# Reordering the first units of a fused attention and expert kernel: turned probabilities, a weight piece and two conditionings moved

## The diff under test

Four lists are reordered; no instruction is added or dropped.

- The splitting of the turned probabilities of units 0, 1 and 2 is moved ahead, by up to one unit: on ScalarE (`pT_high`) and for units 0 and 2 on VectorE (`pT_low`) too.
- The last steps of batch 1's conditioning (`y`, `yhi`, `y_low`) move from the middle of unit 5 to the end of unit 4.
- On GpSimd the weight pieces ("qk", 1, 2), ("v", 1, 1) and ("qk", 1, 3) go ahead of ("o", 0, 0).
- The conditioning of batch 2 starts in unit 5 or 6 instead of 3, and its pieces lie closer together up to unit 8; from unit 9 on it is as before.

```diff
@@ -52,8 +52,8 @@
 COND_DVE, COND_ACT, COND_POOL = (13, 13), (9, 7), (5, 5)
 
 COND_DVE_AT = {
-    1: (("xd", 0, "M"), ("xn", 0, "E"), ("gd", 1, "M"), ("gn", 2, "V"), ("den", 3, "M"), ("r0", 3, "V"), ("r1", 4, "M"), ("y", 5, "M")),
-    2: (("min", 3, "E"), ("xd", 5, "M"), ("xn", 6, "V"), ("gd", 7, "M"), ("gn", 7, "V"), ("den", 9, "V"), ("r0", 10, "M"), ("r1", 11, "M"), ("y", 12, "V")),
+    1: (("xd", 0, "M"), ("xn", 0, "E"), ("gd", 1, "M"), ("gn", 2, "V"), ("den", 3, "M"), ("r0", 3, "V"), ("r1", 4, "M"), ("y", 4, "E")),
+    2: (("min", 6, "M"), ("xd", 6, "M"), ("xn", 7, "M"), ("gd", 7, "V"), ("gn", 8, "V"), ("den", 9, "V"), ("r0", 10, "M"), ("r1", 11, "M"), ("y", 12, "V")),
     3: (("min", 11, "M"), ("xd", 12, "M"), ("xn", 14, "M"), ("gd", 15, "M"), ("gn", 16, "M"), ("den", 17, "M"), ("r0", 18, "M"), ("r1", 19, "M"), ("y", 20, "M")),
     4: (("min", 19, "M"), ("xd", 20, "M"), ("xn", 22, "M"), ("gd", 23, "V"), ("gn", 24, "M"), ("den", 24, "E"), ("r0", 26, "M"), ("r1", 27, "M"), ("y", 28, "M")),
     5: (("min", 27, "E"), ("xd", 29, "M"), ("xn", 30, "M"), ("gd", 31, "V"), ("gn", 32, "E"), ("den", 33, "M"), ("r0", 34, "M"), ("r1", 35, "M"), ("y", 36, "V")),
@@ -61,8 +61,8 @@
     7: (("min", 43, "E"), ("xd", 45, "M"), ("xn", 47, "V"), ("gd", 47, "V"), ("gn", 48, "M"), ("den", 48, "V"), ("r0", 50, "M"), ("r1", 51, "M"), ("y", 53, "V")),
 }
 COND_ACT_AT = {
-    1: (("sxd", 0, "E"), ("sxn", 2, "M"), ("e1", 2, "E"), ("yhi", 5, "M")),
-    2: (("exps", 3, "M"), ("sxd", 6, "M"), ("sxn", 6, "E"), ("e1", 8, "E"), ("yhi", 12, "E")),
+    1: (("sxd", 0, "E"), ("sxn", 2, "M"), ("e1", 2, "E"), ("yhi", 4, "E")),
+    2: (("exps", 5, "E"), ("sxd", 6, "E"), ("sxn", 7, "E"), ("e1", 8, "E"), ("yhi", 12, "E")),
     3: (("exps", 11, "M"), ("sxd", 13, "E"), ("sxn", 14, "E"), ("e1", 16, "M"), ("yhi", 20, "E")),
     4: (("exps", 19, "M"), ("sxd", 21, "E"), ("sxn", 22, "E")),
     5: (("exps", 27, "E"), ("sxd", 30, "M"), ("sxn", 31, "E")),
@@ -70,8 +70,8 @@
     7: (("exps", 43, "E"), ("sxd", 47, "M"), ("sxn", 47, "E")),
 }
 COND_POOL_AT = {
-    1: (("clamp", 0, "M"), ("den", 0, "E"), ("eukv", 2, "E"), ("num", 2, "E"), ("y_low", 5, "M")),
-    2: (("ekv", 3, "E"), ("clamp", 6, "M"), ("den", 7, "E"), ("eukv", 9, "M"), ("num", 11, "M"), ("y_low", 13, "M")),
+    1: (("clamp", 0, "M"), ("den", 0, "E"), ("eukv", 2, "E"), ("num", 2, "E"), ("y_low", 4, "E")),
+    2: (("ekv", 6, "M"), ("clamp", 6, "E"), ("den", 8, "M"), ("eukv", 9, "M"), ("num", 11, "M"), ("y_low", 13, "M")),
     3: (("ekv", 12, "E"), ("clamp", 15, "E"), ("den", 16, "M"), ("eukv", 16, "M"), ("num", 18, "M"), ("y_low", 21, "M")),
     4: (("ekv", 20, "E"), ("clamp", 23, "E"), ("den", 23, "E"), ("eukv", 25, "M"), ("num", 25, "E")),
     5: (("ekv", 28, "M"), ("clamp", 30, "M"), ("den", 32, "M"), ("eukv", 32, "E"), ("num", 32, "E")),
@@ -115,14 +115,14 @@
     ("o", 4, 1, 57, "E"),
 )
 REFILL_POOL = (
-    ("o", 0, 0, 2, "E"),
-    ("o", 0, 1, 6, "E"),
     ("qk", 1, 0, 0, "M"),
     ("qk", 1, 1, 0, "M"),
     ("v", 1, 0, 0, "M"),
     ("qk", 1, 2, 3, "M"),
     ("v", 1, 1, 3, "M"),
     ("qk", 1, 3, 3, "E"),
+    ("o", 0, 0, 3, "E"),
+    ("o", 0, 1, 6, "E"),
     ("o", 1, 0, 9, "M"),
     ("o", 1, 1, 10, "M"),
     ("qk", 2, 0, 26, "M"),
@@ -718,19 +718,25 @@
         do(-1, "E")
         for u in range(UNITS):
             i, h = u // GH, u % GH
-            if u >= 2:
+            if u > 4:
                 pT_high(u - 2)
             exps(u)
+            if u == 1:
+                pT_high(0)
             if 1 <= h <= TT and i > 0:
                 v_high(i, h - 1)
             do(u, "M")
             if u + 2 < UNITS:
                 qk_high(u + 2)
+            if u == 3:
+                pT_high(2)
             if u >= 3:
                 z_high(u - 3)
             shares(u)
             if u < TT:
                 v_high(0, u)
+            if u == 2:
+                pT_high(1)
             do(u, "E")
         pT_high(62)
         z_high(61)
@@ -1021,9 +1027,11 @@
             maxima(u)
             if 1 <= u <= TT:
                 v_low(0, u - 1)
-            if u >= 2:
+            if u == 3 or u > 4:
                 pT_low(u - 2)
             do(u, "M")
+            if u == 1:
+                pT_low(0)
             reciprocals(u)
             do(u, "V")
             i, h = u // GH, u % GH
@@ -1031,6 +1039,8 @@
                 v_low(i, h - 1)
             if u + 2 < UNITS:
                 qk_low(u + 2)
+            if u == 3:
+                pT_low(2)
             if u >= 3:
                 z_low(u - 3)
             do(u, "E")
```

## What the kernel has to compute

```python
# conditioning, scanned over the 256 tokens in both directions
ek, ekv = exp(min(k, 30)), exp(min(k, 30)) * v          # k = v = fside
num = nf + nb - ekv + euk * v                           # nf, nb: forward and backward sums of ekv
den = df + db - ek + euk                                # df, db: of ek;  euk = exp(min(u + k, 30))
y = sigmoid(x) * num / max(den, 1e-8) * (0.8 + 0.2 * tf)
# attention on y, 16 heads of 128
scores = q @ k.T; attn = softmax((scores masked causally) / sqrt(128)); z = attn @ v
x = x + W_O @ z
# then the experts on the second conditioning of x
x = x + sum_e gates[e] * (cond2(x) @ expert_w[e] + expert_b[e])
```

## Where the time went without the edit

| what | before |
|---|---|
| time, median of 3 | 358.46 us (358.39 to 358.51) |
| the profiled execution: time / span | 358.29 us / 356.5 us |
| TensorE busy | 338.7 us (95%) |
| VectorE busy | 308.5 us (87%) |
| ScalarE busy | 251.7 us (71%) |
| GpSimd busy | 223.9 us (63%) |
| TensorE busy from 26 to 50 us, in stretches of 4 us | 4.00, 3.21, 2.13, 3.62, 3.31, 3.46 |
| VectorE busy in the same stretches | 3.28, 3.43, 3.54, 4.00, 4.00, 3.63 |
| ScalarE busy in the same stretches | 4.00, 3.97, 4.00, 3.67, 3.18, 3.00 |
| TensorE busy, 50 to 100 us | 50.00 us |
| one weight piece's low part on GpSimd (line 398) | 1324 ns, mean of 40 |
| one turned low part on VectorE (line 904) | 553 ns, mean of 64 |
| granted TensorE clock | 1.00 throughout |

### Its profile

One profiled execution on the slowest core, in us unless ns is written; L12 is line 12 of the kernel. 1 busy time (PEld: TensorE's weight loads), 2 busy tenths in 40 slices (PEclk: granted clock), 3 DMA queues, 4 the chain that ended last, 5 costly groups with the idle time before them and its releaser, 6 DMA issues.

```text
span 356.5 us, 7425 instructions
## 1 busy us (share of the span) xinstructions
PE 338.7 (95%) x2396; PEld 314.8 (88%) x2396; DVE 308.5 (87%) x888; ACT 251.7 (71%) x685; POOL 223.9 (63%) x237
## 2 busy tenths in 40 slices
PE   0888799999999999999999999999999999999996
PEld 0777689999999999999999999999999989888885
DVE  4988998999999999999998998898756796879865
ACT  5879887989788969887968887888757856321000
POOL 5968887855946597878957996685863635211000
PEclk9999999999999999999999999999999999999999
DMA  4570008100000000013100022100000000000000
GB/s 152 201 235 5 0 2 297 60 4 2 2 0 3 1 2 2 1 61 119 47 13 3 2 60 120 60 2 0 3 0 3 2 0 3 0 0 31 30 31 29
DMA packets 4549, 14.14 MB, mean 40 GB/s; under 512 B 776, under 2 KB 1824, under 8 KB 3872
## 3 DMA queue, kind: packets, MB, share of 16 engines
q1 hardware_dynamic: 4368, 13.67, 11.4%
q10 hardware_dynamic: 144, 0.01, 0.0%
HBM read 12.61 MB, written 1.05 MB: 38 GB/s over the span
## 4 chain that ended last, share of the span: by engine, by line
PE 85%; DVE 7%; ACT 4%; issue 1%; DMA 1%; POOL 0%; DVEq 0%; POOLq 0%
PE psQK L1093 10%; PE psQK L1095 10%; PE psQK L1094 9%; PE psT L1163 6%; PE psO L1093 5%; PE psS L1093 5%; PE psO L1094 4%; PE psO L1095 4%; PE psV L1093 4%; PE psZ L1179 4%; PE psV L1094 4%; PE psV L1095 4%; PE psS L1095 4%; PE psS L1094 4%; PE psS L1148 2%; PE psZ L1181 2%
## 5 line engine op out<-in xcount | busy, mean ns | idle before, releaser
L433 POOL TENSOR_SCALAR prob<-prob,rsum 128x256 f32<-128x256 f32 x60 | 60.0, 999 | 45.0 <-DVE rsum L891 44.7
L658 ACT ACTIVATE prob<-prob,ntop 128x256 f32<-128x256 f32 (+1 forms) x128 | 57.2, 449 | 33.1 <-DVE ntop L883 32.8
L1093 PE MATMUL psQK<-y_hi,w_hi 128*128 128x256 f32 x256 | 73.0, 285 | 1.9 <-DVE y_lo L813 1.0
L1095 PE MATMUL psQK<-y_hi,w_lo 128*128 128x256 f32 x256 | 72.3, 282 | 0.0
L1094 PE MATMUL psQK<-y_lo,w_hi 128*128 128x256 f32 x256 | 72.2, 282 | 0.0
L439 POOL TENSOR_TENSOR z_lo<-z_lo,z_two 128x256 fp32r<-128x256 f32 x64 | 49.0, 766 | 25.9 <-DVE z_lo L909 25.7
L398 POOL TENSOR_TENSOR w_lo<-raw,w_hi 128x512 fp32r<-128x512 f32 x40 | 52.3, 1324 | 6.0 <-ACT w_hi L519 5.9
L1093 PEld LDWEIGHTS psQK<-y_hi,w_hi 128*128 128x128 f32 x256 | 48.7, 190 | 3.9 <-POOL w_lo L398 2.0
L1094 PEld LDWEIGHTS psQK<-y_lo,w_hi 128*128 128x128 f32 x256 | 48.8, 191 | 1.2
L895 DVE TENSOR_TENSOR qk<-psQK,qk 128x512 fp32r<-128x512 f32 x64 | 43.6, 682 | 6.7 <-ACT qk L646 6.2
L1095 PEld LDWEIGHTS psQK<-y_hi,w_lo 128*128 128x128 f32 x256 | 48.8, 191 | 0.0
(11 more groups left out here) (172 smaller groups left out, 1040.0 us busy)
## 6 DMA issues: line engine op xcount, KB each, us to landing
raw<-in_weights SPq DMA_DIRECT2D x5, 1024.0 KB, 6.5
raw<-in_weights SPq DMA_DIRECT2D x10, 512.0 KB, 4.3
out<-fT SPq DMA_DIRECT2D x8, 128.0 KB, 1.7
fT<-in_fT SPq DMA_DIRECT2D x2, 256.0 KB, 5.4
xT<-in_xT SPq DMA_DIRECT2D x2, 256.0 KB, 6.6
fT<-in_fT SPq DMA_DIRECT2D x1, 512.0 KB, 5.4
xT<-in_xT SPq DMA_DIRECT2D x1, 512.0 KB, 5.2
expert_b<-in_expert_b SPq DMA_DIRECT2D x2, 8.0 KB
```

The costliest lines, as they stand in the source:

```text
L433: pool.tensor_scalar(prob[:, k, P:3 * P], prob[:, k, P:3 * P], rsum[:, k, 1:2], None, ALU.mult).then_inc(shared, 1)
L658: ins = act.activation(prob[:, k, lo:hi], prob[:, k, lo:hi], ACT.Exp, scale=-1.0, bias=ntop[:, k, q:q + 1], accum_out=ssum[:, k, q:q + 1])
L1093: pe.matmul(out, ah, bh, start=first and k == 0, stop=False)
L1095: ins = pe.matmul(out, al, bh, start=False, stop=last and k == n - 1)
```

## Forecast, written ahead of the run

TensorE was taken to bound the kernel from about 50 us on, waiting on others before. Its last early wait ending 0.7 us sooner, with deferred scans costing nothing, gave 358.46 - 0.7 = 357.8 us, range 356.8 to 358.7.

## On the chip

Run time went up by 0.98%.

The changed kernel takes 362.00 us (361.96 to 362.03) against 358.49 us (358.39 to 358.56) for the kernel before: 1.0098 times as long, 95% interval 1.0086 to 1.0111, or 3.5 us slower. The forecast was 357.8 us.

What follows compares the result with a forecast made beforehand.

Steps and rivals of the forecast that it cites:

- What bounds the kernel: TensorE bounds the kernel from about 50 us on, without idle time for 50 us; before that it waits on others.
- The early start: Before 47 us, acted-on waits of 4.3 us are the most to gain; 0.7 us was expected, mostly because VectorE stands behind.
- the last early wait: TensorE's wait for v_low, at 46.06 us before, was put 0.7 us sooner (0.5 to 1.0 us).
- The inner steps: Third weight piece 1.3 us sooner, unit 1's turned probabilities up to 0.47 us sooner; then unit 1's values wait for z_low.
- the weight piece's wait: The projection's 0.9 us wait goes, as the third weight piece comes one piece (1.3 us) sooner.
- the inserted turned part: Turned low part of unit 2 (0.55 us), put ahead of the z_low on VectorE: TensorE gains nothing there.
- The deferred scans return in units 6 to 8: Scans taken from VectorE's list ahead of v_low (1.27 us) return in units 6 to 8; TensorE should not wait.
- the way to the slower side: VectorE late in units 7 to 9, one 1.27 us scan pair paid: 359.5 us; slower by over 0.2%: 0.14.

Runs made afterwards that it cites:

- two fills: Changed kernel with GpSimd's product ekv of batch 2 and low part of the second O piece replaced by fills that read nothing: 359.76 us beside 358.32 us, ratio 1.0043.
- no reading operation beside the scans: Changed kernel with four GpSimd operations (product ekv, low part of second O piece, addition den, last z part of unit 3) made fills: 358.96 us beside 358.35 us.

## Looking back

### Why the prediction was wrong

**The main cause of the outcome.** The change is 3.5 us slower because the conditioning of batch 2, moved to units 6 to 8, puts VectorE's scans beside GpSimd operations that read two SBUF tiles, and the two engines hold each other up. Moved alone, it took the kernel before from 358.32 to 361.76 us. With VectorE's list left as changed and four GpSimd operations replaced by fills that read nothing (their results left out), the time fell to 358.96 us beside 358.35 us: 2.9 of the 3.5 us gone, with the three lengthened pairs of scans back from 2.32, 2.30 and 1.90 us to 1.25 to 1.28 us. Reordering two GpSimd pieces alone, with all of the work kept, brought 360.07 us beside 358.32 us: half of the loss gone. What is not shown is how the loss divides between VectorE's longer scans and GpSimd's own lateness: every edit of GpSimd's pieces also relieved GpSimd, the four fills of some 2.7 us of work (an estimate from the durations of the four, 1.29, 1.28, 1.29 and 0.74 us, and of the fills, 0.53 and 0.31 us). The sum of the lengthenings of VectorE's instructions speaks for the scans: 3.4 us where the kernel lost 3.65 us behind its first transposes, 1.55 us where it lost 1.8 us with the two pieces moved, 1.46 us where it lost 1.4 us with two fills. With four fills it was 0.2 us, and a loss remains, of which more below.

**What bounds the kernel: right.** That TensorE has no idle time once the early waits are over held before, from 50 us on, and after from 70 us on; the transposes of unit 10 start 3.77 us later than in the kernel before and those of unit 61 3.76 us later. Whatever is lost or won before is carried to the end.

**The early start: right in its steps, too large in size.** The forecast was that the last early wait, for the low part of v, would end 0.7 us sooner (0.5 to 1.0 us). That v_low started at 45.64 us instead of 46.06 us, and the transposes of unit 5 at 50.52 instead of 50.92 us: 0.4 us, or 0.5 us after the 0.12 us that this trace began late, the lower edge of the forecast. The forecast took 1.27 us of scans and a clamp of 0.4 us out of VectorE's list ahead of it (the clamp stands at 38.79 us in the timeline of before, 0.42 us long) and gave half of that back to ScalarE; VectorE then stood idle for 0.33, 0.31 and 0.32 us waiting for ScalarE just ahead of the low part of v, and more than half went back. The inner steps held as well: the weight piece's wait went from 0.9 to 0.2 us, the transposes of units 1 and 2 came 0.8 and 0.4 us sooner, and all of it was lost by unit 3 (+0.02 us), where the values wait for a z_lo behind VectorE's reciprocal and the inserted turned part. TensorE's wait for z_lo ahead of the values of unit 1 rose from 0.2 to 1.7 us. With the turned probabilities and the weight piece alone the kernel took 358.72 us beside 358.35 us, and its transposes of unit 3 stood where they had stood, so these two gave nothing, as argued; behind that, one scan lengthened by 0.50 us beside GpSimd cost it some 0.3 us.

**The step that failed: "The deferred scans return in units 6 to 8, where VectorE is nearly full; TensorE should just not wait for them."** Here the forecast took a pair of scans at 1.27 us wherever it is placed, and put the cost of its return at nothing. Two forward pairs took 2.32 and 2.30 us and a backward pair 1.90 us, because a GpSimd operation started within the first scan or just ahead of it. The lengthening of VectorE's instructions sums to 3.4 us on a VectorE with hardly any room, and TensorE lost 3.1 us over units 6 to 8. Its waits there are 1.1 us for VectorE's low part of z behind the first pair, and 1.4 us for GpSimd's part of z, which stood on GpSimd's list behind a clamp and a weight piece; the weight piece took 1.73 us beside the scans instead of 1.29 us, and the part of z itself 1.10 us instead of 0.74 us. The Trainium skill, page "SBUF — State Buffer", section "Who interferes with whom", has the rule: a VectorE instruction with two SBUF inputs contends with a GpSimd instruction that reads SBUF, not with one that only writes it, and whichever comes first holds the other up. The traces agree: a reading product stretched the second scan from 0.67 to 1.71 us, a fill that lay across a scan's start left it at 0.67 us. With a GpSimd operation of one input the traces agree only in part, and there the measurement decides: a clamp on GpSimd, begun 0.46 us ahead of a scan and running for 1.03 us beyond the scan's start, left that scan at 696 ns in the kernel before, while the same clamp, begun 0.28 us ahead of one with two GpSimd pieces moved, cost it 0.2 us.

**The evidence stood in the trace of before.** The view of its backward scans by line gives a shortest of 659, a median of 677 and a longest of 1716 ns, and its timelines have a pair of 2.31 us beside a GpSimd addition (VectorE's row, then GpSimd's):

```profile
L777 DVE TENSOR_TENSOR_SCAN tiles<-decay,tiles x26: 659/677/1716, 31.9 to 232.3; 128x256 f32<-128x256 f32 x26
```

```profile
126.28 2.31 DVE L777 TENSOR_TENSOR_SCAN tiles<-decay,tiles 128x256 f32<-128x256 f32 x2
```

```profile
126.36 1.68 POOL L417 TENSOR_TENSOR tiles<-tiles 128x512 f32<-128x512 f32 x1
```

There it costs nothing: TensorE was busy for 20.00 of the 20 us from 120 to 140 us, with VectorE busy for 18.75 us, and the view of waits shows none of TensorE from 75 to 300 us. In units 6 to 8 of the changed kernel the same lengthening reached TensorE. At the old places, up to 75 us, no scan was lengthened; where they met GpSimd, only GpSimd lost (a division of probabilities took 1.72 us instead of 0.93 us). The forecast read neither GpSimd's list nor the spread of the durations. The first meeting was readable from the diff: GpSimd's product waits for the clamp that VectorE does just ahead of the scans, so both are released together.

**Something is left without any lengthened scan.** That the packed conditioning makes v late in units 7 to 9 was named in the forecast as the way to the slower side, at one pair of scans (359.5 us). With four GpSimd operations turned into fills and every scan short, the kernel is still 0.6 us slower than before: between units 8 and 9 it loses 0.8 us, 0.64 us of it in TensorE's wait for the low part of v. Of this, 0.2 us may come from a product of VectorE just ahead, still lengthened beside GpSimd; the rest is laid to the last backward pair of scans, which now stands in unit 8. That is read from the timelines, and no run moves this pair alone. The loss there, 0.8 to 1.1 us, is in each of five kernels with the packed conditioning and in neither of the two that changed the rest without it. So even with short scans the measured kernel was not faster, only within 0.2% of no change.

**The parts together.** With the conditioning of batch 2 at its old place and y of batch 1 sooner, GpSimd's low part of y met the scans: a pair took 2.76 us and the kernel 360.41 us beside 358.32 us. Of the 2.4 us by which the profiled execution was late, 1.1 us came behind that pair; 1.2 us had come before, partly at a lower granted clock (0.83 and 0.74 between 38 and 46 us). In the full change y did no harm, since no scan was left beside it: the whole took 362.00 us, the moved conditioning alone 361.76 us.

### What to carry to other kernels

Before a VectorE instruction with two SBUF inputs is moved, look at what GpSimd runs at its new time, as well as at how full VectorE's list is: a pair of scans of 2.31 us cost nothing where VectorE had 1.25 us of 20 to spare, and two such pairs within 5 us of a full list cost most of 3.5 us; a piece that GpSimd does from the same input as the scan is released at the same moment, and meets it where GpSimd is free. Read the spread of a group's durations, not its mean or one row: a median of 677 ns with a longest of 1716 ns says that place matters. And when a change moves work without adding any, compare each engine's busy time first: here VectorE's 3.5 us more pointed to the cause.

### What the runs showed of the hardware

- Of two scans issued one after the other, the first held up GpSimd's product (1.29 to 1.73 us) and the product then held up the second scan (0.67 to 1.71 us). Both engines lost.
- A GpSimd fill of 0.31 us, which reads nothing, across the start of a scan left it at 668 ns, and a fill of 0.53 us beside a scan stayed at 0.53 us.
- Even VectorE's decays of 128x4 elements went from 0.35 to 0.78 us for two, beside a GpSimd addition of 1.29 us.
- In two of the profiled executions (the conditioning of batch 2 put back, and no reading operation beside the scans) the granted TensorE clock was 0.74 to 0.83 between 38 and 46 us (0.50, the lower of its two levels, 1.2 GHz, from 41 to 43 us in both), after waits of TensorE of 1.8 and 1.7 us ahead of the values of unit 1; in the changed kernel, with a wait of 1.7 us at the same place, it stayed at 1.00. Why is open. View of windows of the run without reading beside the scans:

```profile
38.00:42.00 4.00, 2.77 (x14) 2.66 (x15) 4.00 (x11) 2.75 (x8) 3.51 (x4) 0.77 0.00 0
42.00:46.00 4.00, 4.00 (x23) 3.52 (x23) 3.04 (x11) 2.38 (x9) 2.76 (x4) 0.80 0.00 0
46.00:50.00 4.00, 4.00 (x30) 3.71 (x29) 2.89 (x10) 4.00 (x12) 1.49 (x2) 1.00 0.01 4
```

That execution took 359.48 us, 0.5 us more than the median of its kernel.
